# First edge stage of a four-layer graph network: hidden layer for two steps at a time, both second layers side by side, coefficients laid out by step

### Which function is being tuned?

```python
def tensor_product(x_e, sh, w, C):                 # C: [64, 9, 128]
    acc = sh[:, 0:1] * (x_e @ C[:, 0, :])
    for s in range(1, 9):
        acc = acc + sh[:, s:s + 1] * (x_e @ C[:, s, :])
    return acc * w

def mlp2(x, w1, b1, w2, b2):                       # 64 -> 64 -> 128
    return relu(x @ w1 + b1) @ w2 + b2
...
x_dst = tfn_features[edge_dst]
wk = mlp2(edge_features, k_w1, k_b1, k_w2, k_b2)
wv = mlp2(edge_features, v_w1, v_b1, v_w2, v_b2)
k = tensor_product(x_dst, edge_sh, wk, Cqk).reshape(-1, H, DQK)
v = tensor_product(x_dst, edge_sh, wv, Cv).reshape(-1, H, DV)
attn = einsum('ehd,ehd->eh', q[edge_src], k)
# softmax of attn over the edges of one source node, and the sum of v weighted by it
```

### Which lines change?

The hidden layer is now computed for two steps at once, in every second step: features of odd steps lie on partitions 0 to 63, those of even steps on 64 to 127, the weights `w1` on both, and the two products follow each other directly, into `bH` and `bS`. The two second layers also follow each other directly, into `bW` and `bO`. `wv` gets two places, since it is written ahead of the value product's end of the step before. Two of the four full value products move ahead of the transposes. PE's program repeats in four steps where it did in two. Features are loaded two steps ahead, after the marks. The coefficients lie in DRAM by step, so that each half of the partitions is loaded by one transfer with 10 KB in a stretch, where there were three transfers of rows of 2 KB.

```diff
-                wv = sb(ctx, "wv", [P, SC])
+                wv = sb(ctx, "wv", [P, 2, SC])
...
-                pairs += [(w1[D:P, 0:D], a["k_w1"]), (w1[D:P, D:2 * D], a["v_w1"]), (b1[0:D, :], a["k_b1"]),
+                pairs += [(w1[h * D:(h + 1) * D, k * D:(k + 1) * D], a[n]) for h in range(2) for k, n in enumerate(("k_w1", "v_w1"))]
+                pairs += [ (b1[0:D, :], a["k_b1"]),
...
                             if known_lt(t, T):
                                 if known_ge(t, 2):
-                                    sp.wait_ge(h_ps.h, h_ps.at(t - 1))
-                                sp.dma_start(ef[D:P, par, :], a["ef"][:, bass.ds(t * SC, SC)]).then_inc(ef_in[par].h, 16)
-                                if known_ge(t, 2):
                                     sp.wait_ge(z_ok.h, z_ok.at(t - 1))
-                                sp.dma_start(sh[0:D, par, :, :], a["sh"][0:S9:2, bass.ds(t * SC, SC)].partition_broadcast(D)).then_inc(sh_in[par].h, 16)
-                                sp.dma_start(sh[D:P, par, 0:ZPAIRS - 1, :], a["sh"][1:S9:2, bass.ds(t * SC, SC)].partition_broadcast(D)).then_inc(sh_in[par].h, 16)
-                                sp.dma_start(sh[D:P, par, ZPAIRS - 1:ZPAIRS, :], a["sh"][S9 - 1:S9, bass.ds(t * SC, SC)].partition_broadcast(D)).then_inc(sh_in[par].h, 16)
+                                for h in range(2):
+                                    sp.dma_start(sh[h * D:(h + 1) * D, par, :, :].rearrange("d j e -> d (j e)"),
+                                                 a["sh"][bass.ds(t, 1), h, :].rearrange("t w -> (t w)").partition_broadcast(D)).then_inc(sh_in[par].h, 16)
                                 if known_ge(t, 2):
                                     sp.wait_ge(arg_ok.h, arg_ok.at(t - 1))
                                 sp.dma_start(rst[:, par, :], edges(reset_add, t).partition_broadcast(P)).then_inc(rst_in[par].h, 16)
+                            if known_lt(t, T - 2):
+                                if known_ge(t, 2):
+                                    sp.wait_ge(h_ps.h, h_ps.at(t - 1))
+                                    nc.sync.sem_inc(S("sp_turn").h, 1)
+                                sp.dma_start(ef[D - D * par:P - D * par, (r + 3) // 2 % 2, :], a["ef"][:, bass.ds((t + 2) * SC, SC)]).then_inc(ef_in[par].h, 16)
...
-                        def heads_in(t, par, i):
-
-                            pe.wait_ge(ef_in[par].h, ef_in[par].at((i + 1) * 16))
-                            if known_ge(t, 1):
-                                pe.wait_ge(hid_ok.h, hid_ok.at(t))
-                            nc.tensor.matmul(bH[:], w1[D:P, :], ef[D:P, par, :], start=True, stop=True).then_inc(h_ps.h, 1)
+                        def rows_in(t, par, i):
+
                             pe.wait_ge(x_got[par].h, x_got[par].at((i + 1) * (16 * CH)))
...
+                        def hidden_in(t, par, i, slot):
+
+                            odd, even = slice(0, D), slice(D, P)
+                            if known_ge(t, 1):
+                                pe.wait_ge(ef_in[1].h, ef_in[1].at((i + 1) * 16))
+                                pe.wait_ge(hid_ok.h, hid_ok.at(t))
+                                if known_lt(t, T - 1):
+                                    pe.wait_ge(ef_in[0].h, ef_in[0].at((i + 2) * 16))
+                                    if known_ge(t, 2):
+                                        pe.wait_ge(arg_ok.h, arg_ok.at(t - 1))
+                                nc.tensor.matmul(bH[:], w1[odd, :], ef[odd, slot, :], start=True, stop=True).then_inc(h_ps.h, 1)
+                                if known_lt(t, T - 1):
+                                    nc.tensor.matmul(bS[:], w1[even, :], ef[even, slot, :], start=True, stop=True).then_inc(h_ps.h, 1)
...
                                 nc.tensor.matmul(bW[:], w2[0:D, :], hid[0:D, par, :], start=True, stop=True).then_inc(wk_ps.h, 1)
+                                nc.tensor.matmul(bO[:], w2[D:P, :], hid[D:P, par, :], start=True, stop=True).then_inc(wv_ps.h, 1)
                             if known_lt(t, T - 1):
-                                heads_in(*nxt)
+                                rows_in(*nxt)
+                                if par == 0 or not known_ge(t, 0):
+                                    hidden_in(*nxt, (r + 2) // 2 % 2)
                             if mid:
-                                pe.wait_ge(wk_ok.h, wk_ok.at(t + 1))
-                                nc.tensor.matmul(bW[:], w2[D:P, :], hid[D:P, par, :], start=True, stop=True).then_inc(wv_ps.h, 1)
                                 pe.wait_ge(z_ok.h, z_ok.at(t + 1))
...
-                                contract(bV, cv, par, (ZPAIRS - 1,))
+                                contract(bV, cv, par, (ZPAIRS - 1, 0, 1))
...
-                                contract(bV, cv, par, range(1))
                                 pe.wait_ge(qk_ok.h, qk_ok.at(t + 1))
                                 if known_ge(t, 1):
                                     pe.wait_ge(arg_ok.h, arg_ok.at(t))
+                                if par == 0 and known_lt(t, T - 2):
+                                    pe.wait_ge(hid_ok.h, hid_ok.at(t + 3))
                                 nc.tensor.matmul(bS[:], headsum[:], qk[:], start=True, stop=True).then_inc(s_ps.h, 1)
-                                contract(bV, cv, par, range(1, ZPAIRS - 1)).then_inc(v_ps.h, 1)
+                                contract(bV, cv, par, range(2, ZPAIRS - 1)).then_inc(v_ps.h, 1)
...
-                        run_steps(pe, body, T, before=1, after=1)
+                        run_ring(pe, body, T, before=1, after=1)
...
                                 act.wait_ge(wv_ps.h, wv_ps.at(t + 1))
-                                if known_ge(t, 1):
-                                    act.wait_ge(val_ok.h, val_ok.at(t))
-                                nc.scalar.activation(wv[:], bW[:], ACT.Identity, bias=b2[:, 1:2]).then_inc(wv_ok.h, 1)
+                                if known_ge(t, 2):
+                                    act.wait_ge(val_ok.h, val_ok.at(t - 1))
+                                nc.scalar.activation(wv[:, par, :], bO[:], ACT.Identity, bias=b2[:, 1:2]).then_inc(wv_ok.h, 1)
+                            if known_lt(t, T - 1) and (par == 0 or not known_ge(t, 0)):
+                                act.wait_ge(h_ps.h, h_ps.at(t + 2))
+                                nc.scalar.activation(hid[:, 1 - par, :], bH[:], ACT.Relu, bias=b1[:]).then_inc(hid_ok.h, 1)
+                                if known_ge(t, 0) and known_lt(t, T - 2):
+                                    act.wait_ge(h_ps.h, h_ps.at(t + 3))
+                                    nc.scalar.activation(hid[:, par, :], bS[:], ACT.Relu, bias=b1[:]).then_inc(hid_ok.h, 1)
...
-        "ef": wide("edge_attr_64"), "sh": wide("edge_attr_9"),
+        "ef": wide("edge_attr_64"), "sh": c(wide("edge_attr_9")[[0, 2, 4, 6, 8, 1, 3, 5, 7, 8]].reshape(2, ZPAIRS, T, SC).transpose(2, 0, 1, 3)).reshape(T, 2, ZPAIRS * SC),
```

More of the change, by code:

```diff
@@ L611, in _ @@
                         for t in range(2):
+                            sp.dma_start(ef[D - D * t:P - D * t, t, :], a["ef"][:, t * SC:(t + 1) * SC]).then_inc(ef_in[t].h, 16)
                             sp.dma_start(idx[:, t, :], a["idx"][t:t + 1].rearrange("t p j -> p (t j)")).then_inc(idx_in[t].h, 16)
@@ L651, in heads_in @@
                             mm.then_inc(xT.h, 1)
+                        def hidden_in(t, par, i, slot):
[10 more added lines that the diff above has]
+                                    nc.tensor.matmul(bS[:], w1[even, :], ef[even, slot, :], start=True, stop=True).then_inc(h_ps.h, 1)
+                            else:
+                                pe.wait_ge(ef_in[0].h, ef_in[0].at(16))
+                                nc.tensor.matmul(bH[:], w1[even, :], ef[even, slot, :], start=True, stop=True).then_inc(h_ps.h, 1)
                         def queries_in(t, par, i):
@@ L669, in contract, with body @@
                             return mm
-                        def body(t, par, i):
+                        def body(t, r, k):
+                            par, i = r % 2, nth(r, k)
                             nxt = (t + 1, 1 - par, i + par)
@@ L676, in body @@
                                 if isinstance(t, int) and t == 1:
+                                    pe.wait_ge(wk_ok.h, wk_ok.at(1))
                                     pe.wait_ge(wv_ok.h, wv_ok.at(1))
@@ L697, in body @@
                                 if mid:
+                                    pe.wait_ge(wk_ok.h, wk_ok.at(t + 1))
                                     pe.wait_ge(wv_ok.h, wv_ok.at(t + 1))
@@ L724, in body @@
                                 nc.scalar.activation(wk[:], bW[:], ACT.Identity, bias=b2[:, 0:1]).then_inc(wk_ok.h, 1)
-                            if known_lt(t, T - 1):
-                                act.wait_ge(h_ps.h, h_ps.at(t + 2))
-                                if known_ge(t, 1):
```

(13 more changed lines are left out.)

### Where does the old version spend its time?

The page is one execution under the profiler, slowest core; times in us unless marked ns, Lnnn a source line. Parts: engine busy times, 40 slices in busy tenths (PEclk is TensorE's granted clock), DMA queues, the critical chain, the costliest instruction groups (busy, mean ns, idle before and its releaser), DMA issues. The chain is left out here.

```text
span 6762.2 us, 113725 instructions
## 1 busy us (share of the span) xinstructions
PE 5475.7 (81%) x22651; PEld 3082.3 (46%) x22652; DVE 4569.2 (68%) x9744; ACT 1954.3 (29%) x5150; POOL 3160.1 (47%) x3241
## 2 busy tenths in 40 slices
PE   1999869999999999999994588888846647777775
PEld 0444334444444444444442466666523335555554
DVE  5999857887887887887884376677821136666664
ACT  0333212222222222222221000000010028777783
POOL 1000045555555555555551377777200027767770
PEclk9999979999999999999997577777878869999996
DMA  2333278888888888888881244444247723333330
GB/s 61 124 122 123 106 159 183 182 184 184 181 185 183 182 185 183 182 184 183 182 184 41 62 103 98 101 101 99 65 163 288 265 55 103 99 97 98 97 100 13
DMA packets 769772, 928.20 MB, mean 137 GB/s; under 512 B 220176, under 2 KB 514861, under 8 KB 769354
## 3 DMA queue, kind: packets, MB, share of 16 engines
q1 hardware_dynamic: 665764, 736.38, 41.6%
q0 software_dynamic: 103856, 190.18, 13.2%
HBM read 754.70 MB, written 171.39 MB: 137 GB/s over the span
## 5 line engine op out<-in xcount | busy, mean ns | idle before, releaser
L626 POOL DMA_INDIRECT gx<-tab_dup,idx x784 | 833.9, 1064 | 996.4 <-DMA idx<-in_idx 757.8
L1671 POOL DMA_INDIRECT gx<-tab_q,idx x784 | 745.0, 950 | 1017.0 <-DMA idx<-in_idx 723.4
L633 POOL DMA_INDIRECT gq<-tab_q,idx x784 | 740.5, 945 | 860.7 <-PE bank L658 680.5
L667 PE MATMUL bank<-z,cv 128*128 128x512 f32 (+1 forms) x1960 | 957.3, 602 | 0.0
L981 POOL DMA_INDIRECT gx<-tab,idx x784 | 749.7, 956 | 407.8 <-issue 228.0
L667 PE MATMUL bank<-z,ck 128*128 128x512 f32 (+1 forms) x1960 | 934.2, 614 | 0.0
L767 DVE TENSOR_TENSOR z<-bank,sh 128x2560 f32<-128x2560 f32 x196 | 553.7, 2825 | 195.6 <-PE bank L650 194.7
L1027 PE MATMUL bank<-msg,oh 128*96 128x260 f32 x1824 | 615.7, 497 | 45.1 <-DVE msg L1191 43.1
L667 PEld LDWEIGHTS bank<-z,ck 128*128 128x128 f32 (+1 forms) x1960 | 340.4, 189 | 580.9 <-issue 580.9
L1689 PE MATMUL bank<-vw,oe 128*128 (+1 forms) x1640 | 406.6, 332 | 200.6 <-issue 154.7
L1342 DVE TENSOR_SCALAR adj_hot<-adj_ramp,adj_key 128x400 f16<-128x400 f16 x1568 | 500.3, 319 | 0.0
(11 more groups left out here) (396 smaller groups left out, 9622.8 us busy)
## 6 DMA issues: line engine op xcount, KB each, us to landing
sh<-in_sh SPq DMA_DIRECT2D x196, 640.0 KB
ablk<-adj SPq DMA_DIRECT2D x36, 3200.0 KB, 19.3
sh<-in_sh SPq DMA_DIRECT2D x196, 512.0 KB
adj<-adj_acc SPq DMA_DIRECT2D x392, 200.0 KB, 1.9
dT<-dloc_row SPq DMA_DIRECT2D x401, 192.0 KB
rows<-o SPq DMA_DIRECT2D x196, 272.0 KB, 3.9
rst<-reset_add SPq DMA_DIRECT2D x196, 256.0 KB, 3.4
rows<-gx SPq DMA_DIRECT2D x196, 136.0 KB, 3.1
```

Of the source, the lines that this page charges most:

```text
L626: nc.gpsimd.indirect_dma_start(out=gx[:, par, j, :], out_offset=None, in_=tab_dup, in_offset=bass.IndirectOffsetOnAxis(ap=idx[:, r, j:j + ...
L633: nc.gpsimd.indirect_dma_start(out=gq[:, par, j, :], out_offset=None, in_=tab_q, in_offset=bass.IndirectOffsetOnAxis(ap=idx[:, r, CH + j:C ...
L667: mm = nc.tensor.matmul(bankx[:], coef[r, j, :], z[r, par, j, :], start=(j == first), stop=(j == last))
L1671: nc.gpsimd.indirect_dma_start(out=gx[:, q, c, :], out_offset=None, in_=tab_q, in_offset=bass.IndirectOffsetOnAxis(ap=index, axis=0)).then ...
```

### How fast was the old version?

| | before |
| --- | --- |
| time, median of 3 | 6757.57 us (6757.26 to 6758.26) |
| profiled execution's own time | 6763.97 us |
| its span | 6762.2 us |
| PE busy | 5475.7 us (81% of the span) |
| DVE busy | 4569.2 us (68%) |
| ACT busy | 1954.3 us (29%) |
| POOL busy | 3160.1 us (47%) |
| first edge stage | most of the slices from the fifth to the 21st of 40 |

### What was expected?

PE was taken to set the pace of the first edge stage, with DVE next. 196 steps of 0.97 us give 190 us, less some 10 for stalls, 180 us: 6577 us forecast, range 6550 to 6630.

### What happened to the run time?

Change in run time: -2.2%.

| | before | after |
| --- | --- | --- |
| time, median of 4 | 6757.91 us (6757.26 to 6761.28) | 6610.5 us (6609.48 to 6614.53) |
| ratio, 95% interval | | 0.9782 (0.9765 to 0.9799) |
| span of the profiled execution | 6762.2 us | 6608.7 us |
| PE busy | 5475.7 us | 5387.3 us |
| mean step of the first edge stage | 13.71 us | 12.92 us |

The change makes the kernel 147 us faster. The mean step is taken from the starts of the first second-layer product between 1000 and 3300 us of each trace (167 steps before, 177 after). The difference of 0.79 us over 196 steps is 155 us, beside 153.5 us between the two spans: to within 2 us, all of the gain lies in this stage.

A forecast was written before the change was run, and what follows sets the result against it.

The forecast's parts named there:

- two products on different halves of the rows cost about as much as one: PE, first edge stage: L680 and L645 together take 1.06 us, L685 alone 1.05, so paired second layers share one 1.06.
- PE saves 0.97 us per step: First edge stage: 1.05 for lone L685 plus 0.45 wait, less 0.53 for the hidden pair; PE about 12.7 us.
- DVE comes next: First edge stage: DVE busy 10.95 us per step plus its 1.25 us wait for L710, 12.2 us.
- this stalls PE's short steps by 0.1 to 0.2 us: First edge stage: PE's short steps run just beside DVE's 12.2 us, an estimated stall, little on average.
- the wider stretches of the coefficients lighten the DMA: Loads of sh: wider stretches, fewer transfers; DMA share 0.83, otherwise 0.89 at 12.7 us; no time of its own.
- this keeps the coefficients ahead of `z`: First edge stage: the lighter DMA load gives no time of its own but keeps coefficients ahead of z.
- The allowance of some 10 us for stalls: First edge stage: some 10 us taken off the 190 us from 196 steps of 0.97, leaving 180 us.
- The rival given: DMA: long stretches spread badly, sh late, z waits; half a microsecond per step over today's period, 6855 us; slower: chance 0.04.

### Why the prediction held for PE and missed on the coefficients

The main cause: PE set the pace of the stage, and the new order takes two things off its path, a lone product on half of the array and the wait for ACT in front of it. The lone product cost 1.05 us and 0.10 more on each side of it, where PE goes over from products on 128 partitions to products on 64 and back: 1.25 us per step, of which the hidden layer's pair, in every second step, takes back 0.63. The wait was 0.45 to 0.55 us. Together that is 1.12 us per step; DVE, which comes next, takes back 0.35 us in every second step, which leaves 0.95. The step became 0.97 us shorter once the coefficients came in time, and 0.79 us shorter as long as they did not. With the new order and the old layout of the coefficients the ratio was 0.9783, with the whole change 0.9782, with the new layout alone 0.9999.

The forecast was 6577 us, the measured time 6610.5; the gain was 147 us where 180 were forecast. By its steps:

- That two products on different halves of the rows cost about as much as one: right. A pair took 1.06 us in each use, and a lone product 1.05 us.
- That PE saves 0.97 us per step, with steps of about 12.2 and 13.2 us in turn: the total held for the undisturbed pace. When the coefficients were loaded earlier, the steps were 12.28 and 13.20 us throughout, 12.74 on average, 0.97 under the 13.71 of before, and the kernel took 6575.86 us, 189 us under the kernel before. But the sum had the products on 64 partitions too cheap by the 0.10 us on each side, the lone one that goes as well as the pair that comes. The pair takes 1.26 us of a long step and not 1.06, so PE by itself would need about 13.20 - 1.26 = 11.94 us for a short step (an estimate), not 12.2.
- That DVE comes next, with 12.2 us from its busy time and the round trip for the head sum: right. The undisturbed short step takes 12.28 us, and DVE is idle in it only for that round trip, 1.22 us.
- That this stalls PE's short steps by 0.1 to 0.2 us: too small. The head sum and the product behind it come 0.35 us later in a short step than in a long one. As DVE sets the short step, this stall swallows what PE's sum had missed. The two wrong sizes nearly cancel, so it is partly luck that the mean of the steps came out as forecast.
- That the wider stretches of the coefficients lighten the DMA: right, its share fell from 0.83 to 0.80 at the same 184 GB/s with the layout alone. That this keeps the coefficients ahead of `z`: wrong, and this is the step that failed. From 1500 to 3000 us `z` waited for them in 66 of 116 steps, 59.5 us in all, and the mean step of the stage was 12.92 instead of 12.74 us. The allowance of some 10 us for stalls had no term for it; over 196 steps the 0.18 us are 35 us, and loading earlier gave 41.5 us (188.9 - 147.4, each to the kernel before measured beside it).
- The rival given was late coefficients through long stretches that spread badly. The lateness came, but not for that reason: with the new order and the old rows of 2 KB `z` waited as well, 77.5 us in the same 1500. The transfers are issued behind the restart marks, whose issue waits 9 us per step for DVE's `arg`; `z` then starts 10.2 to 12.3 us after the issue. In the kernel before, the coefficients stood at the same place, about 2.5 us behind the marks, and at its step of 13.71 us `z` never waited for them from 1500 to 3000 us; at the new pace it does. Issued ahead of the marks, as soon as their place is free, they arrive in time in either layout, at 6575.86 and 6576.47 us. So the pace brought out an order in the load queue that had been free of cost before.

How the 189 us divide is seen with one more product over 64 partitions put into each short step: 89 us came back, which is the worth of computing the hidden layer for two steps at once, and 100 us stayed. These 0.51 us per step are put down to the wait for ACT that is gone, which was 0.45 to 0.55 us; bringing back the wait alone was not tried. The two value products that now run ahead of the transposes have no visible part in it: from the first key product to the next second layer PE took 10.45 us before and 10.50 in the run with the extra product.

The cause of the scatter, some transfers landing in time and others up to 2 us late, was not tried. That a load asked for earlier ends it shows that there is slack to be had, not what makes one transfer slower than the next.

### What carries over to other kernels?

When PE sets the pace, look for products that use half of its rows and have no partner, and for a bank that two of them share with an eviction in between; both are read off the timeline in one step. Take what such a product is worth from the distance between the rows around it, not from its own row alone: here the pair's own rows said 1.06 us and the step 1.26. Before a step is made shorter, check for each load how long after its issue its user starts, and what stands ahead of the issue in its queue: a load whose place is free should not stand behind one that waits for the end of the step. Making a load cheaper for the DMA engines is worth nothing where no one waits for it, and an earlier issue did what the cheaper form could not.

### What was not expected of the hardware?

Two transfers of 640 KB each, issued together, came late: in the 66 steps in which `z` waited for them, it started 10.2 to 12.3 us after the issue, in a stage in which all transfers together moved 194 GB/s at a DMA share of 0.84. The share alone, well under 1, did not tell that they would be late. Stretches of 10 KB in place of 2 KB lowered the share by 0.03 at the pace of before, and by 0.05 at the faster pace (0.84 beside 0.89 at 198 and 197 GB/s), with no effect on the time (a ratio of 0.9999 for the layout alone, and 6575.86 beside 6576.47 us with the earlier issue).

A product on 64 partitions between products on 128 cost 0.10 us on each side: the transposes ahead of it took 0.59 us to the next start for 0.49, and the nine key instructions behind it 4.32 us for 4.22. In the run with the extra product it was the same for a product without a partner, so having a partner is not what costs it.
